# Attention: the band mask as 64 one-hot rows of the score contraction

### What does this kernel compute?

```python
def _attend(q, k, v):
    pos = jnp.arange(T)
    rel = pos[None, :] - pos[:, None]
    slopes = jnp.power(2.0, -8.0 * jnp.arange(H, dtype=jnp.float32) / H)
    alibi = slopes[:, None, None] * rel.astype(jnp.float32)
    bias = jnp.concatenate([alibi, alibi], axis=-1)
    delta = -rel
    ssm_mask = (delta >= 0) & (delta < W_SSM)
    att_mask = (delta >= 0) & (delta < W_ATT)
    mask = jnp.concatenate([ssm_mask, att_mask], axis=-1)
    scores = jnp.einsum('bhqd,bhkd->bhqk', q, k) / np.sqrt(D).astype(np.float32)
    scores = scores + bias[None]
    scores = jnp.where(mask[None, None], scores, -jnp.inf)
    wei = jax.nn.softmax(scores, axis=-1)
    return jnp.einsum('bhqk,bhkd->bhqd', wei, v)
```

### What does the change do?

The stacked rows of the score contraction grow from 96 to 115: 64 of them are one-hot in the query's position within its half of the batch, and the keys' rows against them hold 0 or -1e30. As one-hot rows of 64 tell only the position within a half, keys are held twice (`f`), and queries are ordered by half. The mask tile and its products go. Query-major scores of the first half use only the first 64 keys of each set, those of the second half leave out the first 32 keys; the unit becomes 2 x 224 or 4 x 128 columns, 12 units a batch. The parts are stored per batch in the order in which they are loaded, keys of the tokens ahead of those of the context. Stack buffers take more of `wall`, so 8 experts instead of 9 are loaded ahead.

```diff
-SLOPE, NS, NQ = 48, 96, 99
+SLOPE, FEAT, NS, NQ = 48, 51, 115, 118
+HQ = P // 2
+UNITS_ALL = 12
...
-LATE = 9
+LATE = 8
...
-        qd = nc.dram_tensor("q_parts_by_row", [3, HD, H0, T], BF16, kind="Internal").ap()
-        kd = nc.dram_tensor("k_parts_by_row", [6, HD, G0, 2, T], BF16, kind="Internal").ap()
+        qd = nc.dram_tensor("q_parts_by_row", [B, 2, 3, HD, H0 * HQ], BF16, kind="Internal").ap()
+        kd = nc.dram_tensor("k_parts_by_row", [B, 3, HD, G0 * 2, P], BF16, kind="Internal").ap()
...
-        masks = sb("masks", [P, 3, 512], BF16)
...
-        k_stack = [wall[:, at_k + 1024 * i: at_k + 1024 * (i + 1)].bitcast(BF16)
-                   .rearrange("p (g s t) -> p g s t", g=G0, s=2) for i in range(BUFS)]
-        at_p = at_k + 1024 * BUFS
+        k_stack = [wall[:, at_k + 2048 * i: at_k + 2048 * (i + 1)].bitcast(BF16)
+                   .rearrange("p (f g s t) -> p f g s t", f=2, g=G0, s=2) for i in range(BUFS)]
+        at_p = at_k + 2048 * BUFS
...
-        def stack_load(sp, b, p, wait=True):
-            if wait:
-                sp.wait_ge(S["s_done"], 16 * b - 15)
-            ts = slice(P * b, P * b + P) if isinstance(b, int) else bass.ds(b * P, P)
-            sp.dma_start(k_stack[p][0:6 * HD].rearrange("p g s t -> p (g s) t"),
-                         kd[:, :, :, :, ts].rearrange("r d g s t -> (r d) (g s) t")).then_inc(stack_in[p], 16)
-            for r0, n in ((0, 3), (24, 2), (40, 1)):
-                sp.dma_start(q_stack[p][r0:r0 + HD * n, :].rearrange("p (h t) -> p h t", h=H0),
-                             qd[0:n, :, :, ts].rearrange("j d h t -> (j d) h t")).then_inc(stack_in[p], 16)
-        STACKED = 16 * 4
+        WRITTEN = 16 * 7
+        def parts_store(sp, b):
+            for m in range(2):
+                for j in range(3):
+                    sp.dma_start(qd[b, :, j, 4 * m:4 * m + 4, :].rearrange("f d (h r) -> (d h) f r", h=H0),
+                                 q_parts[:, j, m, P * b:P * (b + 1)].rearrange("p (f r) -> p f r", f=2)
+                                 ).then_inc(parts_out[b], 16)
+            sp.dma_start(kd[b].rearrange("j d g t -> (d g) j t"),
+                         k_parts[:, :, P * b:P * (b + 1)]).then_inc(parts_out[b], 16)
+        def stack_load(sp, b, p):
+            sp.wait_ge(parts_out[b], WRITTEN)
+            if b >= BUFS:
+                sp.wait_ge(S["s_done"], UNITS_ALL * (b - 1) + 1)
+            for j, r0, n in ((0, 0, 3), (1, 24, 2), (2, 40, 1)):
+                for i in range(n):
+                    sp.dma_start(k_stack[p][r0 + HD * i:r0 + HD * (i + 1)].rearrange("p f g s t -> p f (g s t)"),
+                                 kd[b, j].rearrange("d g t -> d (g t)").unsqueeze(1)
+                                 .to_broadcast([HD, 2, 2048])).then_inc(stack_in[p], 16)
+                sp.dma_start(q_stack[p][r0:r0 + HD * n, :].rearrange("p (f c) -> p f c", f=2),
+                             qd[b, :, 0:n].rearrange("f j d c -> (j d) f c")
+                             ).then_inc(stack_in[p], 16)
+        STACKED = 16 * 9
...
-            sp.wait_ge(S["stack_zero"], 2)
             for p in range(BUFS):
-                sp.dma_start(q_stack[p][SLOPE:SLOPE + 3, :], a["slope_rows"]).then_inc(S["const_rows"], 16)
-                sp.dma_start(k_stack[p][SLOPE:SLOPE + 3], a["key_rows"][0:3]).then_inc(S["const_rows"], 16)
-                sp.dma_start(k_stack[p][NS:NQ], a["key_rows"][3:6]).then_inc(S["const_rows"], 16)
+                sp.dma_start(q_stack[p][SLOPE:NS, :], a["q_rows"]).then_inc(S["const_rows"], 16)
+                sp.dma_start(k_stack[p][SLOPE:NS].rearrange("p f g s t -> p (f g s t)"), a["k_rows"]
+                             ).then_inc(S["const_rows"], 16)
+                sp.dma_start(k_stack[p][NS:NQ].rearrange("p f g s t -> p (f g s t)"), a["one_rows"]
+                             ).then_inc(S["const_rows"], 16)
...
-            for u in range(6):
-                hf, m = divmod(u, 3)
-                ts = slice(HALF * hf, HALF * (hf + 1))
-                sp.wait_ge(S["qk_split"], u + 1)
-                if m < 2:
-                    sp.dma_start(qd[:, 4 * m:4 * m + 4, :, ts].rearrange("j d h t -> (d h) j t"),
-                                 q_parts[:, :, m, ts]).then_inc(parts_out[hf], 16)
-                else:
-                    for j, r0, n in ((0, 0, 3), (1, 3, 2), (2, 5, 1)):
-                        sp.dma_start(kd[r0:r0 + n, :, :, :, ts].rearrange("r d g s t -> (d g s) r t"),
-                                     k_parts[:, j, ts].unsqueeze(1).to_broadcast([P, n, HALF])
-                                     ).then_inc(parts_out[hf], 16)
-                if u == 2:
-                    sp.wait_ge(parts_out[0], 5 * 16)
-                    stack_load(sp, 0, 0, wait=False)
-                    stack_load(sp, 1, 1, wait=False)
-            sp.wait_ge(parts_out[1], 5 * 16)
+            sp.wait_ge(S["qk_split"], 3)
+            parts_store(sp, 0)
+            parts_store(sp, 1)
+            stack_load(sp, 0, 0)
+            parts_store(sp, 2)
+            stack_load(sp, 1, 1)
+            parts_store(sp, 3)
+            stack_load(sp, 2, 2)
+            sp.wait_ge(S["qk_split"], 6)
+            parts_store(sp, 4)
...
-            experts(0, 3)
-            with sp.Fori(0, 2) as i:
-                stack_load(sp, 2 + BUFS * i, 2)
-                stack_load(sp, 3 + BUFS * i, 0)
-                experts(3 * i + 3, 3)
-                stack_load(sp, 4 + BUFS * i, 1)
+            experts(0, 4)
+            stack_load(sp, 3, 0)
+            parts_store(sp, 5)
+            experts(4, 2)
+            stack_load(sp, 4, 1)
+            parts_store(sp, 6)
+            stack_load(sp, 5, 2)
+            parts_store(sp, 7)
+            experts(6, 2)
+            stack_load(sp, 6, 0)
+            stack_load(sp, 7, 1)
             sp.wait_ge(S["pv_done"], 2 * B)
-            experts(9, 3)
+            experts(8, 4)
...
-            pool.memset(wall[:, att:at_k], 0.0).then_inc(S["stack_zero"], 1)
-            pool.memset(wall[:, at_k:at_p], 0.0).then_inc(S["stack_zero"], 1)
...
-        UNITS = [4, 4, 4, 4, 0, 0, 0, 0]
-        UNITS_FIRST = [10, 2, 2, 2, 0, 0, 0, 0]
+        UNITS = [3, 3, 3, 3, 0, 0, 0, 0]
+        UNITS_FIRST = [6, 2, 2, 2, 0, 0, 0, 0]
...
-                dve.wait_ge(S["s_done"], 16 * b + u + 1)
-                dve.tensor_reduce(mx[:, p, 2 * u:2 * u + 2],
-                                  bk(u % 2).rearrange("p (h k) -> p h k", h=2), AX.X, ALU.max
-                                  ).then_inc(S["s_reduced"], 1)
+                dve.wait_ge(S["s_done"], UNITS_ALL * b + u + 1)
+                m, part = divmod(u, 3)
+                if part < 2:
+                    g = 2 * m + part
+                    dve.tensor_reduce(mx[:, p, 1, 2 * g:2 * g + 2],
+                                      bk(u % 2)[:, 0:448].rearrange("p (h k) -> p h k", h=2), AX.X, ALU.max
+                                      ).then_inc(S["s_reduced"], 1)
+                else:
+                    dve.tensor_reduce(mx[:, p, 0, 4 * m:4 * m + 4],
+                                      bk(u % 2).rearrange("p (h k) -> p h k", h=4), AX.X, ALU.max
+                                      ).then_inc(S["s_reduced"], 1)
...
-                act.activation(half_T, bk(2), ACT.Copy).then_inc(S["half_copied"], 1)
+                act.activation(half_T.rearrange("p (j f r) -> p f j r", j=HG, f=2),
+                               bk(2).rearrange("p (f j r) -> p f j r", f=2, j=HG), ACT.Copy
+                               ).then_inc(S["half_copied"], 1)
...
             def scores_q(b, p, u, first=False):
                 if not (first and u < 2):
-                    pe.wait_ge(S["s_reduced"], 16 * b + u - 1)
+                    pe.wait_ge(S["s_reduced"], UNITS_ALL * b + u - 1)
                 o = bk(u % 2)
-                pe.matmul(o, identb[:, :], masks[:, 0, :], start=True, stop=True)
-                for h in (2 * u, 2 * u + 1):
-                    ins = pe.matmul(o[:, 256 * (h % 2):256 * (h % 2) + 256],
-                                    q_stack[p][0:NS, P * h:P * (h + 1)],
-                                    k_stack[p][0:NS, h // HG].rearrange("p s t -> p (s t)"),
-                                    start=False, stop=True, skip_group_check=True)
+                m, part = divmod(u, 3)
+                if part < 2:
+                    g = 2 * m + part
+                    for i in range(2):
+                        c0 = 2048 + 256 * g + P * i
+                        ins = pe.matmul(o[:, 224 * i:224 * (i + 1)], q_stack[p][0:NS, c0:c0 + P],
+                                        k_stack[p][0:NS, 1, g].rearrange("p s t -> p (s t)")[:, WIN_ATT:2 * P],
+                                        start=True, stop=True)
+                else:
+                    for i in range(4):
+                        g = 2 * m + i // 2
+                        c0 = 256 * g + P * (i % 2)
```

(61 more changed lines are left out.)

### Where does the old version spend its time?

One profiled execution on the slowest core, in us unless ns is written; L12 is line 12 of the kernel. 1 busy time (PEld: TensorE's weight loads), 2 busy tenths in 40 slices (PEclk: granted clock), 3 DMA queues, 4 the chain that ended last, 5 costly groups with the idle time before them and its releaser, 6 DMA issues.

```text
span 616.9 us, 8932 instructions
## 1 busy us (share of the span) xinstructions
PE 509.6 (83%) x2650; PEld 315.4 (51%) x2651; DVE 280.8 (46%) x737; ACT 175.5 (28%) x341; POOL 169.0 (27%) x165
## 2 busy tenths in 40 slices
PE   4977799999999996199999989748988894799980
PEld 2452245444444434188888888413437563455540
DVE  2475657756665624811111111079995821122224
ACT  0210054444444462033333333100003221344430
POOL 6000000000000000135565555435731076033330
PEclk9996799999999997589999999787986998699995
DMA  7068927340830009612222122493202034011116
GB/s 263 16 129 141 245 29 217 41 41 15 229 40 2 2 1 339 283 44 69 60 68 68 61 66 60 122 410 103 51 9 70 0 93 96 16 44 43 42 52 213
DMA packets 42687, 60.02 MB, mean 97 GB/s; under 512 B 23659, under 2 KB 37387, under 8 KB 41629
## 3 DMA queue, kind: packets, MB, share of 16 engines
q1 hardware_dynamic: 36326, 45.34, 26.4%
q0 software_dynamic: 5184, 14.16, 8.0%
q10 hardware_dynamic: 1152, 0.20, 0.2%
HBM read 46.10 MB, written 13.39 MB: 96 GB/s over the span
## 4 chain that ended last, share of the span: by engine, by line
PE 62%; DMA 15%; DVE 8%; issue 5%; POOL 5%; ACT 2%; SPq 1%; ACTq 0%; POOLq 0%; DVEq 0%
PE st_ps L1199 10%; DMA parts<-rows,src_row 7%; PE bank L1170 5%; PE bank L1175 5%; PE bank L1301 5%; PE bank L1341 5%; PE st_ps L1324 4%; PE st_ps L1326 4%; PE bank L1303 4%; POOL wall L418 3%; PE st_ps L1151 2%; PE st_ps L1233 2%; PE bank L1269 2%; DMA parts<-results 2%; DVE mx L779 1%
## 5 line engine op out<-in xcount | busy, mean ns | idle before, releaser
L779 DVE TENSOR_REDUCE mx<-bank 128x2 f32<-128x512 f32 x128 | 84.8, 689 | 43.3 <-PE bank L1303 40.5
L1199 PE MATMUL st_ps<-wall,parts 128*128 (+1 forms) x340 | 87.5, 389 | 0.7 <-DVE parts L688 0.7
L424 POOL DMA_INDIRECT results<-parts,dst_row x54 | 52.9, 980 | 105.0 <-ACT parts L971 105.0
L667 DVE COPY h_sb<-wall 128x1024 f32 x31 | 21.6, 697 | 99.3 <-PE bank L1170 98.2
L1199 PEld LDWEIGHTS st_ps<-wall,parts 128*128 128x128 f32 (+1 forms) x340 | 58.5, 189 | 14.0 <-issue 8.6
L1170 PEld LDWEIGHTS bank<-parts,h_sb 128*128 128x128 f32 x496 | 61.4, 196 | 3.7 <-ACT parts L952 1.8
L1170 PE MATMUL bank<-parts,h_sb 128*128 128x128 f32 x496 | 62.4, 280 | 1.0 <-ACT parts L952 1.0
L1301 PE MATMUL bank<-masks,identb 128*128 128x512 bf16 x128 | 52.0, 406 | 12.7 <-DMA wall<-q_parts_by_row 8.1
L1303 PE MATMUL bank<-wall 96*128 96x256 bf16 x256 | 51.9, 285 | 0.0
L1324 PE MATMUL st_ps<-masks,identb 128*128 128x512 bf16 x128 | 49.4, 386 | 2.3 <-DMA wall<-msplit 2.3
L418 POOL DMA_INDIRECT parts<-rows,src_row x31 | 42.1, 1358 | 32.3 <-DVE src_row L652 18.8
(11 more groups left out here) (175 smaller groups left out, 741.5 us busy)
## 6 DMA issues: line engine op xcount, KB each, us to landing
wall<-in_w_moe SPq DMA_DIRECT2D x4, 3072.0 KB, 12.5
wall<-in_w_moe SPq DMA_DIRECT2D x1, 4864.0 KB, 17.2
wall<-in_w_moe SPq DMA_DIRECT2D x1, 4096.0 KB, 15.7
parts<-results SPq DMA_DIRECT2D x16, 256.0 KB, 4.6
rows<-h_sb SPq DMA_DIRECT2D x8, 256.0 KB, 4.4
wall<-kernels_with_d SPq DMA_DIRECT2D x16, 128.0 KB, 3.3
q_parts_by_row<-parts SPq DMA_DIRECT2D x4, 384.0 KB, 4.0
wall<-k_parts_by_row SPq DMA_DIRECT2D x8, 192.0 KB
```

The lines of the kernel that those rows point to most:

```text
L424: pool.indirect_dma_start(yd[:, :], bass.IndirectOffsetOnAxis(dst_row[:, t:t + 1], 0), y_sb[p], None).then_inc(m["stored"][p], 16)
L779: dve.tensor_reduce(mx[:, p, 2 * u:2 * u + 2], bk(u % 2).rearrange("p (h k) -> p h k", h=2), AX.X, ALU.max).then_inc(S["s_reduced"], 1)
L1199: ins = pe.matmul(bk(6 + p)[:, 0:D], hidden[p][0:r, P * c:P * (c + 1)], weights[0:r, bass.ds(e, 1), w0:w0 + D].rearrange("p o n -> p (o n) ...
```

### What were the times without the change?

| | us |
|---|---|
| time, median of 3 runs (619.32 to 619.87) | 619.48 |
| span of the profiled execution | 616.9 |
| PE busy | 509.6 (83%) |
| VectorE busy | 280.8 (46%) |
| ScalarE busy | 175.5 (28%) |
| reductions for the row maxima (L779), 128 of them | 84.8 busy |
| mask products, query-major (L1301) and key-major (L1324) | 52.0 and 49.4 busy |
| score products, query-major (L1303) and key-major (L1326) | 51.9 and 49.1 busy |

### What did the forecast say?

TensorE paced attention before; after, no engine alone bounds a batch, estimated at 16 us. Seven batches save 35 us, first scores 4, last batch 2, against 5 allowed: about -36 us, so 584 us, 8 in 10 between 574 and 599.

### What happened to the run time?

Change in run time: +12.7%.

The kernel with the change takes 696.96 us (median of 4, 694.33 to 698.58) against 619.4 us before (616.61 to 619.87): a ratio of 1.127, 95% interval 1.123 to 1.131. The profiled execution's span is 696.6 us instead of 616.9. Both parts of that are large, and they have opposite signs.

| us from the span's start | before | after |
|---|---|---|
| first score product of attention | 50.05 | 151.25 |
| last value products end | 232.27 | 311.81 |
| attention between the two | 182.2 | 160.6 |
| span | 616.9 | 696.6 |

A forecast was written before the change was run, and what follows sets the result against it.

The forecast's parts named there:

- the allowance of 5 us: Before and after attention: constant rows, 128-byte stores ahead of the first load, and later 1 MB more expert weights cost 5 us.
- -36 us: Whole kernel: the forecast's sum of gains in attention less the 5 us allowed against them.
- The gain of the loop: Attention loop: a batch falls from 21.13 to 16 us, with TensorE needing about 13 us and value products awaiting exponentials.
- The first batch's scores: Start of attention, hidden by nothing: these scores lose some 4 us.
- The gain over all batches: Attention: about 5 us less in each of seven batches, 35 us, and 2 us less in the last.
- The way to a slower kernel that the forecast named: Attention loop: TensorE gets the lower clock, 13 us become 26 a batch, ending at 653 us; slower overall had chance 0.06.

### Why was the prediction wrong?

**The step that failed is the allowance of 5 us for everything that the change adds before the first scores.** The forecast named 3.3 MB of constant rows, small stores and two batches of stores ahead of the first load, and gave them 5 us together. They cost 101.2 us: the first score product moved from 50.05 to 151.25 us. The constant rows were named by their bytes alone, with no time for moving them. With the rows cut as 64 and 3, so that all DMA engines carried them, the last of these bytes moved at 31 us, before the first store at 34.5 us. But a load of 67 rows was carried by one DMA engine: in the stall the mean DMA share was 0.06 to 0.07 and the rate 27 GB/s, so each of the six loads of 536 KB took some 19.4 us, one after the other, and the stores of the split queries and keys, issued by SyncE behind them, had to wait. The forecast summed up to -36 us and the span grew by 79.7 us: of the 116 us between them 96 are this start and some 19 the loop, below.

**That is the main cause of the measured 77.6 us.** Six such loads alone, put into the kernel before with nothing else of the change, took it from 619.5 to 726.7 us. With the 67 rows of the changed kernel loaded as 64 and 3, the same bytes in the same order, it took 597.45 us instead of 696.96. Cut as 53 and 14 it took 676.35 us, with the DMA share in the stall again at 0.07: shorter loads are no cure where the row count stays awkward. The bytes as such are excluded by the first cut, and the 128-byte stores, the doubled keys and the many key loads account for at most the 5.2 us by which its first scores still come later than before. With the constant rows spread over the DMA engines, the 5 us would have been about right.

The Trainium skill, in "DMA: Bandwidth & Descriptors", section "Why a DMA increments its semaphore by 16 and not by 1", states that a transfer runs on the largest number of engines, up to 16, that divides the size of the slowest dimension on both sides; its example of 127 partitions falls to one engine. By that rule 67 and 53 rows, both prime, run on one engine and 64 rows on all sixteen. The traces here agree: 0.06 to 0.07 of the DMA engines busy with 67 and 53 rows, and a full share, 1.07 as the profile counts it, at 252 GB/s in the stretch with 64 rows. The runs by themselves show 64 against 67 and 53 and do not tell which property of the number decides. The same page of the Trainium skill, in its section "Specifications", gives about 27 GiB/s (29 GB/s) for one engine; the trace's 27 GB/s is close to it.

**The gain of the loop was right for an undisturbed batch.** Taking the mask products and part of the score columns away was to shorten a batch from 21.13 us to 16, with TensorE busy for 13 us and the value products waiting for the exponentials: an undisturbed batch took 16.04 us. With the rows split as 64 and 3, TensorE was busy 13.5 us in the 16 us from 120 to 136 us. In the changed kernel the chain goes through the exponentials, as forecast; three issues of transfers by ScalarE ahead of one of them, 1.8 us, were not in the forecast. The 16 us were an estimate and not a sum, so part of the exact agreement is luck. The first batch's scores, which nothing hides, were to lose 4 us: with the rows split as 64 and 3 they took 8.5 us (55.22 to 63.73) instead of 13.3 (50.05 to 63.39).

**The gain over all batches was mis-sized.** The forecast counted 5 us for each of seven batches and 2 for the last, about 41 us with the first scores. In the kernel as changed attention lost 21.6 us; with the rows split as 64 and 3 it lost 182.2 - 155.7 = 26.5 us. The missing 14.5 us are about the size of longer waits for the three rows of negated maxima, which ScalarE sends through DMA: in the kernel before only one long one, 6.66 us, stood on the chain in front of the first exponentials; with the split it is 8.44 us, and two more of 7.95 and 3.85 us stand there, 13.6 us more in all. The changed kernel without the split has four long ones, of 7.40, 8.91, 3.92 and 6.18 us. That shorter batches need these rows sooner, with more in the queues ahead of them, is the likely reason and was not tried. Fetching the first expert weights only after attention (one run) shortened the second wait to 1.88 us, so most of that one came from the weights; two waits of about 4 us stood in the loop even then. No store of the parts moved in them, as the DMA engines had been idle just before; the loads of a later batch's parts, which set out with the maxima's rows, are the likely cause, argued and not shown.

**The way to a slower kernel that the forecast named did not happen, save for short stretches behind waits.** TensorE, waiting a fifth of the time, was to be granted the lower clock for whole batches of the loop. Busy time by stretch of the changed kernel (stretch, length, busy us of TensorE, its weight loads, VectorE, ScalarE and GpSimd with counts, then granted clock, DMA share, GB/s), once in the stall's end and twice in the loop:

```profile
140.00:170.00 30.00, 10.09 (x49) 4.07 (x49) 12.24 (x23) 0.00 (x0) 0.00 (x0) 0.50 0.73 110
...
200.00:230.00 30.00, 23.77 (x199) 12.70 (x198) 16.55 (x39) 16.79 (x20) 0.59 (x2) 1.00 0.45 68
230.00:260.00 30.00, 22.73 (x164) 11.21 (x161) 16.01 (x38) 13.59 (x17) 0.58 (x2) 0.89 0.42 104
```

With TensorE busy 23.8 of 30 us the full clock was granted, the level of 2.4 GHz. The lower level, 1.2 GHz, stands where TensorE had been idle before: in the stall and through the first batch's scores behind it, and for 3 to 7 us at three of the waits in the loop. The 0.89 of the third line holds such a piece: behind the wait of 6.18 us four score products took 1.03 us on the chain, and 0.45 us later in the run (at 300.75 us). The way that did happen, a transfer that uses one DMA engine of sixteen, was not among the rivals.

### What carries over to other kernels?

Before a transfer is costed by its bytes, look at the number of rows that it names: here 64 rows moved with the DMA engines full and 67 or 53 rows on one of sixteen, and cutting 67 into 64 and 3 was worth 99.5 us. Where the chain stands on an issue queue, the load shown there may be innocent: a load of three rows, 24 KB in all, stood for 21 us behind 67-row loads; the mean DMA share of the stretch, one sixteenth here, hints at how many engines are at work. And when a loop gets shorter, look at what small transfers inside it wait behind, since their slack shrinks with it.

### What did the hardware show that was not expected?

A load of 67 rows of 8 KB occupied one DMA engine for about 19.4 us, at 27 GB/s while the other fifteen had next to nothing to do, and the issue of a three-row load behind such loads lasted up to 21.5 us, where it took 0.27 us without them. A transfer of 8 KB for the maxima's rows, 1.9 us from issue to landing in the median, took 7.4 to 8.9 us on the chain while 4 MB of weights or the loads and stores of the parts were moving.
